# The step order of a two-phase, four-engine software pipeline laid out anew

**Profiler page.** How to read it: one execution, slowest core, us unless ns; L and a number is a source line. 1 busy time by engine, 2 the same in 40 slices (tenths; PEclk the granted TensorE clock), 3 DMA queues, 4 the chain that set the end, 5 groups by cost and what they waited for, 6 DMA issues and landing times.

```text
span 460.0 us, 14562 instructions
## 1 busy us (share of the span) xinstructions
PE 394.2 (86%) x4208; PEld 292.8 (64%) x4208; DVE 393.2 (85%) x1558; ACT 326.7 (71%) x803; POOL 307.2 (67%) x530
## 2 busy tenths in 40 slices
PE   0238999999999999999999999854589999999996
PEld 0125577676677676767667767633477778777764
DVE  4386679999969999999996989986348999999995
ACT  1134689889869888988985978833447888887763
POOL 5376338766847866866784775774676788878731
PEclk9999999999869999999996999985558999999999
DMA  1733332000000000000000000000000000000011
GB/s 45 225 93 94 101 105 70 3 0 0 0 0 0 0 0 0 0 0 0 0 0 0 0 2 2 2 2 0 0 0 2 14 11 23 23 12 23 14 36 36
DMA packets 13787, 10.77 MB, mean 23 GB/s; under 512 B 9344, under 2 KB 11584, under 8 KB 13632
## 3 DMA queue, kind: packets, MB, share of 16 engines
q1 hardware_dynamic: 13760, 10.45, 8.1%
HBM read 8.33 MB, written 2.11 MB: 23 GB/s over the span
## 4 chain that ended last, share of the span: by engine, by line
PE 43%; DVE 29%; issue 14%; ACT 5%; POOL 3%; DMA 2%; DVEq 2%; POOLq 0%; SPq 0%; ACTq 0%
PE ps_dn L706 5%; PE ps_t L753 5%; DVE hTl L1102 4%; PE ps_x L820 4%; PE ps_t L760 4%; DVE prod L1113 3%; DVE graph L973 3%; PE ps_t L746 2%; ACT x L438 2%; PE ps_xp L623 2%; DMA W<-weights 2%; PE ps_dn L805 2%; PE ps_up L678 2%; PE ps_dn L691 2%; PE ps_up L679 1%
## 5 line engine op out<-in xcount | busy, mean ns | idle before, releaser
L489 ACT ACTIVATE hT<-ps_up,W 128x512 f32<-128x512 f32 x128 | 85.6, 680 | 6.6 <-PE ps_up L679 5.4
L378 POOL TENSOR_TENSOR H<-H,prod 128x256 f32 (+1 forms) x64 | 52.1, 814 | 45.8 <-DVE prod L1113 42.8
L706 PEld LDWEIGHTS ps_dn<-W,hT 128*128 128x128 f32 x512 | 69.1, 197 | 5.6 <-ACT hT L489 0.6
L706 PE MATMUL ps_dn<-W,hT 128*128 128x64 f32 x512 | 66.0, 273 | 0.0
L380 POOL TENSOR_TENSOR H<-H,prod 128x256 f32 (+1 forms) x64 | 51.7, 807 | 8.3 <-POOL H L378 3.3
L678 PE MATMUL ps_up<-XS,w_hi 128*128 (+1 forms) x128 | 51.5, 402 | 0.8 <-ACT hT L489 0.8
L679 PE MATMUL ps_up<-XS,w_lo 128*128 (+1 forms) x128 | 51.3, 401 | 0.0
L1113 DVE TENSOR_TENSOR prod<-ps_dn,CW 128x512 f32<-128x512 f32 x64 | 43.7, 683 | 3.2 <-PE ps_dn L706 1.8
L1102 DVE TENSOR_TENSOR hTl<-hT,hTh 128x512 f16<-128x512 f32 x64 | 45.6, 713 | 0.7 <-ACT hTh L495 0.6
L495 ACT ACTIVATE hTh<-hT 128x512 f16<-128x512 f32 x64 | 40.3, 630 | 1.5
L438 ACT ACTIVATE x<-H,nmr_att,rstd_att 128x64 f32 (+1 forms) x64 | 22.9, 429 | 18.7 <-POOL nmr_att L370 9.5
(11 more groups left out here) (226 smaller groups left out, 1366.5 us busy)
## 6 DMA issues: line engine op xcount, KB each, us to landing
tok_b<-tok SPq DMA_DIRECT2D x16, 256.0 KB, 2.9
pos_b<-pos_scratch SPq DMA_DIRECT2D x16, 128.0 KB, 3.2
out<-H SPq DMA_DIRECT2D x16, 128.0 KB, 2.0
W<-weights SPq DMA_DIRECT2D x1, 1740.0 KB, 8.8
W<-weights SPq DMA_DIRECT2D x1, 161.0 KB, 2.3
tok_i<-tok SPq DMA_DIRECT2D x1, 32.0 KB, 2.1
tok_ci<-tok_cols SPq DMA_DIRECT2D x1, 32.0 KB, 2.0
emb_last<-emb_tail SPq DMA_DIRECT2D x1, 24.0 KB, 2.1
```

The lines of the kernel that those rows point to most:

```text
L378: pool.tensor_tensor(Hg3(m), Hg3(m), prod[:, k, :, 0, :], ALU.add).then_inc(sum_a, 1)
L489: act.activation(hT[:, e % 4, :], ps_up[e % 2][:, :], ACT.Gelu, bias=w("b1")[:, e:e + 1], scale=1.0 / WS).then_inc(gelu_rdy, 1)
L706: last = pe.matmul(ps_dn[p % 2][:, c:c + D], hid[:, s * T:(s + 1) * T], wgt, start=False, stop=True, skip_group_check=True)
```

**Starting point.**

- median of 3 runs: 457.27 us (455.99 to 457.87)
- span of the profiled execution: 460.0 us
- TensorE busy: 394.2 us (86%)
- VectorE busy: 393.2 us (85%)
- ScalarE busy: 326.7 us (71%)
- GpSimd busy: 307.2 us (67%)

**Reference program.**

```python
h = tok(x)                          # A_in^T @ (normalised pos. embedding @ W_in^T) + b_oah
h = h + rnn(layernorm(h))           # tanh recurrence over the 64 sequences, batch = 128 positions
h = h + moe(layernorm(h))           # 8 experts 64->128->64, exact gelu, softmax weights of the top 2
h = h + attention(layernorm(h))     # q = k = v, 128x128 scores for each sequence
h = h + routed_ffn(layernorm(h))    # argmax of 32 experts, 64->16->64, relu twice
```

**Patch.** The lists of all four engines are put in another order in both phases. Where a list now begins at another step of the same cycle, the `k` of the steps that moved across the cut changes with it. No step is added or taken away, and no tile, wait or operation inside a step is changed. VectorE's front `top` goes from 5 to 6, and in the back phase GpSimd's goes from 7 to 10, TensorE's from 5 to 6, VectorE's from 6 to 7.

```diff
--- before.py
+++ after.py
@@ -391,13 +391,13 @@
                                    ALU.mult).then_inc(win_rdy, 1)
 
             def front(i):
+                step(expert_sum, i - 4, 0)
                 step(rstd_of, i - 1, "rnn", x1_rdy)
+                step(expert_sum, i - 4, 1)
                 step(scale_w_in, i)
-                step(expert_sum, i - 4, 1)
                 step(rstd_of, i - 2, "moe", x2_rdy)
                 step(expert_sum, i - 4, 2)
                 step(expert_sum, i - 4, 3)
-                step(expert_sum, i - 3, 0)
 
             run(pool, front, 4, (prepare_router, prepare_first))
 
@@ -420,13 +420,13 @@
                 pool.tensor_tensor(Hg(f), Hg(f), y[:, :], ALU.add).then_inc(fin_rdy, 1)
 
             def back(i):
-                step(rstd_of, i - 3, "ffn", x4_rdy)
-                step(normalise_ffn, i - 3)
-                step(add_context, i - 2)
-                step(finish, i - 7)
-                step(rstd_of, i, "att", x3_rdy)
-
-            run(pool, back, 7)
+                step(rstd_of, i - 4, "att", x3_rdy)
+                step(rstd_of, i - 6, "ffn", x4_rdy)
+                step(normalise_ffn, i - 6)
+                step(finish, i - 10)
+                step(add_context, i - 5)
+
+            run(pool, back, 10)
 
         @block.scalar
         def _(act):
@@ -495,30 +495,30 @@
                 act.activation(hTh[:, e // 2 % 2, :], hT[:, e % 4, :], ACT.Copy).then_inc(high_rdy, 1)
 
             def front(i):
-                step(normalise, i - 2, "rnn", x1, x1T_mm, x1_rdy)
-                step(pe_out, i - 1)
-                step(gelu, i - 4, 1)
-                step(logit_tanh, i - 4)
-                step(hidden_high, i - 4, 1)
-                step(gelu, i - 4, 2)
-                step(x1T_out, i - 2)
-                step(hn_out, i - 1)
-                step(gelu, i - 4, 3)
-                step(hidden_high, i - 4, 3)
-                step(normalise, i - 3, "moe", x2, x2p_rdy, x2_rdy)
-                step(tanh, i - 2, 0)
-                step(gelu, i - 4, 4)
-                step(gelu, i - 4, 5)
-                step(hidden_high, i - 4, 5)
-                step(tanh, i - 2, 1)
-                step(gelu, i - 4, 6)
                 step(xs_out, i - 3)
                 step(tanh, i - 2, 2)
+                step(gelu, i - 4, 6)
+                step(pe_squares, i)
                 step(gelu, i - 4, 7)
+                step(tanh, i - 2, 3)
                 step(hidden_high, i - 4, 7)
-                step(tanh, i - 2, 3)
-                step(pe_squares, i)
+                step(logit_tanh, i - 3)
                 step(gelu, i - 3, 0)
+                step(normalise, i - 1, "rnn", x1, x1T_mm, x1_rdy)
+                step(gelu, i - 3, 1)
+                step(pe_out, i)
+                step(hidden_high, i - 3, 1)
+                step(gelu, i - 3, 2)
+                step(x1T_out, i - 1)
+                step(hn_out, i)
+                step(gelu, i - 3, 3)
+                step(normalise, i - 2, "moe", x2, x2p_rdy, x2_rdy)
+                step(tanh, i - 1, 0)
+                step(hidden_high, i - 3, 3)
+                step(gelu, i - 3, 4)
+                step(gelu, i - 3, 5)
+                step(tanh, i - 1, 1)
+                step(hidden_high, i - 3, 5)
 
 
             act.wait_ge(consts, 1)
@@ -561,16 +561,16 @@
                 act.activation(f1h[:, c, :], ps_f1[c][:, :], ACT.Relu).then_inc(relu_rdy, 1)
 
             def back(i):
+                step(x3T_out, i - 1)
+                step(relu, i - 5, 1)
+                step(relu, i - 5, 2)
                 step(xs4_out, i - 3)
                 step(exp, i - 1)
-                step(relu, i - 5, 2)
                 step(route_out, i - 4)
                 step(relu, i - 5, 3)
                 step(normalise, i, "att", x3, ctx_mm, x3_rdy)
                 step(high_half, i - 2)
                 step(relu, i - 4, 0)
-                step(x3T_out, i)
-                step(relu, i - 4, 1)
 
             run(act, back, 5)
 
@@ -708,33 +708,33 @@
                 last.then_inc(dn_mm, 1)
 
             def front(i):
-                step(turn_x1, i - 2)
-                step(project, i - 1)
-                step(up, i - 4, 3)
-                step(down, i - 4, 0)
-                step(up, i - 4, 4)
                 step(down, i - 4, 1)
-                step(rnn_input, i - 2)
-                step(gather, i - 1)
+                step(rnn_step, i - 2, 1)
                 step(up, i - 4, 5)
                 step(down, i - 4, 2)
-                step(rnn_step, i - 2, 1)
+                step(turn_x2, i - 3)
+                step(rnn_step, i - 2, 2)
                 step(up, i - 4, 6)
+                step(embed, i)
+                step(up, i - 4, 7)
+                step(gate, i - 3)
                 step(down, i - 4, 3)
-                step(turn_x2, i - 3)
-                step(up, i - 4, 7)
-                step(rnn_step, i - 2, 2)
-                step(embed, i)
+                step(rnn_step, i - 2, 3)
                 step(down, i - 4, 4)
-                step(rnn_step, i - 2, 3)
-                step(gate, i - 3)
                 step(up, i - 3, 0)
                 step(down, i - 4, 5)
                 step(states_back, i - 2)
                 step(up, i - 3, 1)
+                step(up, i - 3, 2)
                 step(down, i - 4, 6)
-                step(up, i - 3, 2)
+                step(turn_x1, i - 1)
                 step(down, i - 4, 7)
+                step(up, i - 3, 3)
+                step(project, i)
+                step(up, i - 3, 4)
+                step(rnn_input, i - 1)
+                step(gather, i)
+                step(down, i - 3, 0)
 
             run(pe, front, 4)
 
@@ -823,22 +823,22 @@
                 last.then_inc(f2_mm, 1)
 
             def back(i):
-                step(router, i - 3)
-                step(context, i - 1)
-                step(second, i - 5, 0)
-                step(second, i - 5, 1)
-                step(first, i - 4, 0)
-                step(second, i - 5, 2)
-                step(first, i - 4, 1)
-                step(turn_x3, i)
-                step(second, i - 5, 3)
-                step(first, i - 4, 2)
-                step(turn_x4, i - 2)
-                step(scores, i)
-                step(first, i - 4, 3)
-                step(turn_route, i - 3)
-
-            run(pe, back, 5)
+                step(scores, i - 2)
+                step(first, i - 6, 3)
+                step(turn_route, i - 5)
+                step(router, i - 4)
+                step(context, i - 2)
+                step(second, i - 6, 0)
+                step(first, i - 5, 0)
+                step(second, i - 6, 1)
+                step(second, i - 6, 2)
+                step(first, i - 5, 1)
+                step(turn_x3, i - 1)
+                step(second, i - 6, 3)
+                step(first, i - 5, 2)
+                step(turn_x4, i - 3)
+
+            run(pe, back, 6)
 
         @block.vector
         def _(dve):
@@ -1115,54 +1115,54 @@
                                   cw.unsqueeze(3).broadcast_to([P, GS, 2, D]), ALU.mult).then_inc(prod_rdy, 1)
 
             def front(i):
-                step(top2, i - 5, 9)
+                step(top2, i - 5, 11)
                 step(hn_low, i - 2)
-                step(softmax8, i - 5, 4)
-                step(top2, i - 5, 10)
+                step(weigh, i - 6, 3)
+                step(top2, i - 5, 12)
+                step(degree, i - 2)
                 step(softmax8, i - 5, 5)
-                step(top2, i - 5, 11)
-                step(softmax8, i - 5, 6)
-                step(top2, i - 5, 12)
-                step(hidden_low, i - 5, 3)
-                step(degree, i - 2)
-                step(softmax8, i - 5, 7)
                 step(inverse_degree, i - 2)
                 step(high_half, i - 4, x2, x2_parts, x2_rdy, xsT_mm, hi2_rdy)
+                step(softmax8, i - 5, 6)
+                step(softmax8, i - 5, 7)
+                step(embedded, i - 2)
                 step(softmax8, i - 5, 8)
                 step(low_half, i - 4, x2, x2_parts, hi2_rdy, x2p_rdy)
-                step(embedded, i - 2)
                 step(weigh, i - 5, 0)
-                step(hidden_low, i - 5, 5)
+                step(hidden_low, i - 5, 3)
                 step(stats_in, i - 2, "rnn", h1_rdy)
                 step(stats_out, i - 2, "rnn")
+                step(one_hot, i)
+                step(top2, i - 4, 0)
+                step(top2, i - 4, 1)
+                step(hidden_low, i - 5, 5)
+                step(top2, i - 4, 2)
+                step(top2, i - 4, 3)
                 step(weigh, i - 5, 1)
                 step(equal_tokens, i - 1, 0)
-                step(top2, i - 4, 0)
-                step(top2, i - 4, 1)
-                step(equal_tokens, i - 1, 1)
+                step(top2, i - 4, 4)
+                step(weigh, i - 5, 2)
+                step(add_states, i - 3)
+                step(softmax8, i - 4, 0)
```

(66 more changed lines are left out.)

**After the run.** Run time went down by 3.4%.

The changed kernel takes 442.68 us (441.62 to 443.80, four runs) against 457.51 us (the median of four runs as well): 14.8 us less, ratio 0.9663 with a 95% interval of 0.9619 to 0.9707. The span of the profiled execution is 440.7 us, against 460.0 us before; these two are further apart than the medians, as the profiled execution of the old kernel held two front rounds with a stretch at half clock. Busy times after: TensorE 381.9 us (87%), VectorE 371.4 us (84%), ScalarE 320.0 us (73%), GpSimd 310.1 us (70%). VectorE executes the same 1558 instructions in 21.8 us less than before.

A forecast was written before the change was run, and what follows sets the result against it. The prediction took TensorE and VectorE to bind together in front rounds and both to saturate the back phase. Of 7 us of bank waits about half would return, leaving some 4 us gained: 453.5 us, range 445 to 460.

The forecast's parts named there:

- At most 7.5 us of idle time can be ordered away: Front phase, full rounds: TensorE is busy 142.5 of 150 us, so reordering can remove at most 7.5 us of its idle time.
- TensorE and VectorE bind together: Full front rounds: both engines set the time, busy 142.5 and 139.4 us of 150 us.
- The sign: Whole kernel: the change makes it faster, chance 0.53; within 0.5% 0.27, slower 0.20.
- the back phase could not shorten unless operations changed their length: Back phase, 360 to 440 us: TensorE and VectorE are busy over 99% of 80 us, so no order alone shortens it.
- The bank wait: Front down projection: TensorE's 5.3 us in nine waits for VectorE's third weighting should clear, 7 us over twelve full rounds.
- The 5.8 us that VectorE waited for the gate logits: Front phase: VectorE's 5.8 us of waiting for the gate logits may shrink too.
- Half of the estimated gain returning as waits: Projection to gather and first five expert steps: shortened distances return about half of 7 us, leaving some 4 us.
- The way to the slower side: Only two TensorE steps between projection and gather: 0.7 us wait in each of 16 rounds adds 11 us, about 462 us.
- The transition: Between the phases: ScalarE's 9.5 us wait for GpSimd's first attention statistics and TensorE's 9.2 us behind it stay.

**Why the prediction was wrong.**

**The main cause.** In the old front phase VectorE was busy 98.6% of a round of 16.04 us, and part of that was no work: small operations with both inputs in SBUF stood still until a long operation of GpSimd ended. The step that masks the best expert, 32 elements a partition, took 1255 ns; in the new order it takes 157 ns. With GpSimd's expert additions cut to an eighth of their columns, the old order fell from 16.04 to 14.47 us a round and from 457.7 to 428.2 us (6 us of that between the phases); the new order fell only from 15.10 to 15.03 us a round. So these additions cost the old order 1.57 us a round and the new one 0.07. When GpSimd kept its full time but spent it on an operation on 4 elements, the old order stayed at 14.48 us a round and took 431.6 us. The new order gets back 1.50 us of standing still and gives 0.56 us for an order that is otherwise worse: 0.94 us net in each full round. In the two profiles the 15 rounds from the first addition of the recurrent states to the last took 240.1 and 220.4 us; without the 4.1 and 3.4 us that two rounds at half clock added before, that is 12.2 us of gain. With only the front lists new the kernel took 444.7 us, so most of the gain lies there. It was not separated which of the new front lists moved the collisions away: with VectorE's alone the engines waited for one another and the kernel took 569.1 us.

The Trainium skill describes this, in the page *SBUF — State Buffer*, sections "Who interferes with whom" and "Summary: rules for kernel authors": a VectorE instruction with two SBUF inputs contends with a GpSimd instruction that reads SBUF, and the second to issue waits until the first finishes. The trace agrees in kind: the held step began 0.09 us after a GpSimd operation and ended 0.05 us after a GpSimd addition. It waited for two GpSimd operations in a row, not for one. By the first of these sections an instruction with at most one SBUF input, outside VectorE's two-port modes, does not contend. The trace agrees: VectorE's weighting, with one input in PSUM, began under one of these GpSimd operations 28 times in the old kernel and never took more than 0.69 us, as it does elsewhere.

**"At most 7.5 us of idle time can be ordered away" was the step that failed.** The prediction took busy time as fixed work and only TensorE's idle time as something an order can change. But the busy time of VectorE over the span fell from 393.2 to 371.4 us with the same 1558 instructions. "TensorE and VectorE bind together" was misread as well: it came from a mean over 150 us that holds two stretches at half clock. In the undisturbed rounds VectorE was busy 98.6% and TensorE 93.8%, so VectorE alone bound. The sign came out as forecast, but for a reason that the prediction did not have. It did say that the back phase could not shorten unless operations changed their length, and then gave that no size. They did: the low half of the routed block's input took 947 ns in the back phase before and 425 ns after. The back round went only from 7.41 to 7.32 us, as TensorE was busy all of the time there.

**The bank wait was a symptom.** The prediction priced 7 us for TensorE's wait for VectorE's third weighting of a bank of PSUM. With that one step moved in the old order the wait was gone, and the kernel took 459.2 us, no faster: the round grew from 16.04 to 16.50 us, another small step of VectorE now took 1310 ns, and TensorE waited 1.0 us a round for VectorE at another place. TensorE had waited because VectorE was late, wherever the weighting stood. In the changed kernel the bank wait is gone too; its removal alone gave nothing.

**The 5.8 us that VectorE waited for the gate logits were misread.** The prediction counted them as a wait that a shorter distance might shrink. They were two waits, 3.0 us at most. They are in the two rounds of 20.12 and 19.49 us in which TensorE's granted clock was at half speed (1.2 instead of 2.4 GHz) for 10.24 us each, and there was none in the rounds between.

**The clock was a term that the prediction put at nothing.** Where its clock is on record, an execution of the old kernel had a mean granted clock between 0.931 (462.7 us) and 0.953 (454.1 us); the four of the changed one had 0.953 or 0.954. (One old execution of 461.1 us had 0.954, so the clock is not all of the scatter.) The old kernel's five executions at 0.951 to 0.953 took 452.5 to 455.3 us, 9.9 to 12.6 us more than the changed one. So of the 14.8 us an estimated 2 to 5 us come from half-clock stretches in the front phase that no longer occur. Why they went was not tried. With the weighting moved in the old order the clock was 0.950 to 0.957, which fits that it lost only 1.5 us in spite of 0.46 us more a round.

**Half of the estimated gain returning as waits** is of the right kind: TensorE now waits 3.3 us in 150 us for the low half of the hidden values. The 0.56 us a round by which the new order is slower once nothing stands still is the fuller measure of what the new order costs.

**The way to the slower side came about in part.** The prediction feared the two steps between projection and gather, with a wait of 0.7 us a round at the gather. No wait of TensorE at the gather shows. But ScalarE waits 8.9 us in nine times for the projection, and in the profile after, that wait lies on the chain that ended last:

```profile
165.66 0.39 ACT L460 ACTIVATE hn_hi<-ps_t 128x256 f16<-128x256 f32 x1 [1.03 <-PE ps_t L596]
```

```profile
164.59 1.05 PE ps_t L596 x8
...
165.94 0.33 ACT hT L489
166.84 1.11 ACT x L438 x3
```

From the projection the chain goes through ScalarE to its normalisation and on to VectorE, again 15 us later. So this distance probably is part of the 0.56 us a round; how much was not tried.

**The transition was right.** TensorE's longest wait between the phases went from 9.2 to 8.4 us, and ScalarE's for GpSimd from 9.5 to 8.8 us: both remain, as the same sequence of steps leads there.

**What to carry to other kernels.**

Before idle time is counted, compare the length of each small operation with its shortest instance. One that takes several times its minimum beside a streaming operation of GpSimd is waiting while it is shown as busy, and reordering can win more than the visible idle time. Moving the operand or the work elsewhere was not tried here. A saturated engine is a bound only once its operations are at their own lengths. A mean over stretches of different clock can hide which engine binds. Lists of several engines are one design: a list taken alone out of a set that fits can be far worse than either whole set (569 us here).

**What the runs showed of the hardware.**

- An operation of GpSimd that takes long but streams little does not hold VectorE for its length. In the changed kernel GpSimd's power on 4 elements ran from 147.17 for 1.03 us, and two steps of VectorE with both inputs in SBUF ran beneath it in 0.17 and 0.16 us. Where such a power was put between the shortened additions of the old order, 38 small steps with two SBUF inputs began under it and none took over 0.20 us. The page of the Trainium skill named above (*SBUF — State Buffer*, "Summary: rules for kernel authors") says that the second one to issue is blocked until the first finishes. Here the measurement differs, and it decides.
- A VectorE step can be held through two GpSimd operations in a row. The masking step of 0.16 us began behind a product of GpSimd and ended after the addition that followed it without a gap, in 12 of the 16 rounds of the old kernel; in those it took 0.88 to 1.26 us.
- A VectorE operation with a single SBUF input is held as well when it is a `tensor_scalar` from SBUF to SBUF: one on 32 elements a partition (`lden`) took 516 ns in the changed kernel and 172 ns (median) with GpSimd's additions cut.
- What is held depends on how the two engines meet in time. It repeated from round to round (old front rounds of 16.03 to 16.04 us), and it can differ between kernels with the same lists: back rounds of 7.41 us in the kernel before and of 7.58 us behind the new front lists.
